# The scan's transposed matrices: transposing transfers in place of TensorE and ScalarE

## What was changed

`X0T` and `X1T` are written by transfers that SP issues with `transpose=True`, one per unit and weight (128x512 bf16, 128 KB), six in a beat, from SBUF to SBUF. The twelve PE transposes and ACT's copies of X0T go; the product `X1T` and its copies go. `X0` is now scaled on DVE in three instructions, one for each weight. `A` and `A1` wait for the transfer of their weight; before, `A` waited for one semaphore and `A1` for the copies. The lists of PE and ACT are reordered, `grads01` now ahead of `A1`, and the banks' parity changes from `A1` on. SP takes the store of the output four stages late, then the X1 transfers, the X0 transfers, and the loads.

```diff
--- before.py
+++ after.py
@@ -1674,10 +1674,12 @@
         total_ps, total_done = sem("total_ps"), sem("total_done")
         g_norm_done = sem("g_norm_done")
         X0_done = sem("X0_done")
-        X0T_ps, X0T_done = sem("X0T_ps"), sem("X0T_done")
+        X0T_in = [[sem(f"X0T_in{p}{k}") for k in range(3)] for p in range(UNITS)]
         A_ps, A_done, AA_ps, B_done = sem("A_ps"), sem("A_done"), sem("AA_ps"), sem("B_done")
         A1_ps, A1_done, AA1_ps, B1_done = sem("A1_ps"), sem("A1_done"), sem("AA1_ps"), sem("B1_done")
-        X1T_ps, X1T_done, X1_ps, X1_done = sem("X1T_ps"), sem("X1T_done"), sem("X1_ps"), sem("X1_done")
+        X1_ps, X1_done = sem("X1_ps"), sem("X1_done")
+        turns = sem("turns")
+        X1T_in = [[sem(f"X1T_in{p}{k}") for k in range(3)] for p in range(UNITS)]
         step_ps, wT_added = sem("step_ps"), sem("wT_added")
         w_squared, w_sums, w_roots, wT_done = (sem("w_squared"), sem("w_sums"), sem("w_roots"),
                                                sem("wT_done"))
@@ -1689,7 +1691,7 @@
 
 
 
-        FIRST_BANK = {"A": 0, "AA": 1, "X1T": 0, "X1": 1, "A1": 0, "AA1": 1, "step": 0, "w_turn": 0}
+        FIRST_BANK = {"A": 0, "AA": 1, "X1": 0, "A1": 1, "AA1": 0, "step": 1, "w_turn": 0}
 
         def bank_of(stage, u, k):
             return bank[u][(FIRST_BANK[stage] + k) % 2]
@@ -1750,20 +1752,19 @@
 
 
 
-        TENSOR_BEAT = (("step", 3, (2,)), ("AA", 2, (1, 2)), ("gates", 0), ("squares", 1), ("X1T", 2),
-                       ("X1", 2, (0,)), ("totals", 1), ("X1", 2, (1, 2)), ("A1", 2, (0, 1)),
-                       ("grads01", 0), ("A1", 2, (2,)), ("w_turn", 3, (0,)), ("AA1", 2, (0,)),
-                       ("w_turn", 3, (1,)), ("grads2", 0), ("AA1", 2, (1,)), ("w_turn", 3, (2,)),
-                       ("x0t", 1), ("AA1", 2, (2,)), ("q_in", 3), ("A", 1, (0, 1)), ("step", 2, (0, 1)),
-                       ("A", 1, (2,)), ("AA", 1, (0,)), ("q_out", 3))
-        SCALAR_BEAT = (("squares", 1), ("w_square", 3), ("gates", 0), ("X1T", 2), ("X1", 2),
-                       ("A1", 2, (0, 1)), ("grads01", 0), ("A1", 2, (2,)), ("w_turn", 3), ("x0t", 1),
-                       ("grads2", 0), ("q_in", 3), ("A", 1), ("q_out", 3))
+        TENSOR_BEAT = (("step", 3, (2,)), ("AA", 2, (1, 2)), ("gates", 0), ("squares", 1), ("X1", 2, (0, 1)),
+                       ("totals", 1), ("X1", 2, (2,)), ("grads01", 0), ("A1", 2, (0, 1)),
+                       ("w_turn", 3, (0,)), ("A1", 2, (2,)), ("w_turn", 3, (1,)), ("AA1", 2, (0,)),
+                       ("grads2", 0), ("AA1", 2, (1,)), ("w_turn", 3, (2,)), ("AA1", 2, (2,)), ("q_in", 3),
+                       ("A", 1, (0, 1)), ("step", 2, (0, 1)), ("A", 1, (2,)), ("AA", 1, (0,)), ("q_out", 3))
+        SCALAR_BEAT = (("squares", 1), ("w_square", 3), ("gates", 0), ("X1", 2), ("grads01", 0),
+                       ("A1", 2, (0, 1)), ("w_turn", 3, (0,)), ("A1", 2, (2,)), ("w_turn", 3, (1,)),
+                       ("grads2", 0), ("w_turn", 3, (2,)), ("q_in", 3), ("A", 1), ("q_out", 3))
         VECTOR_BEAT = (("step", 3, (0,)), ("AA", 2, (0,)), ("step", 3, (1, 2)), ("AA", 2, (1, 2)),
                        ("w_sum", 3), ("totals", 1), ("gates", 0), ("total_out", 1), ("slopes", 0),
                        ("w_scale", 3), ("scale_G", 1), ("AA1", 2), ("q_in", 3))
         POOL_BEAT = (("g_root", 2), ("gates", 0), ("w_root", 3))
-        SYNC_BEAT = (("next_kv", 0), ("next_q", 2), ("store", 2))
+        SYNC_BEAT = (("store", 4), ("x1t", 2, ALL), ("x0t", 1, ALL), ("next_kv", 0), ("next_q", 3))
 
         @block.sync
         def _(sp):
@@ -1798,7 +1799,19 @@
                 sp.wait_ge(o_done, n.once_credited)
                 sp.dma_start(o_out[n.row], o[:, u, :]).then_inc(o_stored[u], 16)
 
-            over_chunks(sp, {"next_kv": next_kv, "next_q": next_q, "store": store}, SYNC_BEAT)
+            def turned(given, of, into, done):
+                def stage(u, n, weights):
+                    for k in weights:
+                        sp.wait_ge(given, n.of[k])
+                        sp.sem_inc(turns, 1)
+                        sp.dma_start(into[u][:, k], of[u][:, k].rearrange("n h p -> n (h p)")
+                                     .rearrange("n (h p) -> n h p", p=P), transpose=True)\
+                            .then_inc(done[u][k], 16)
+                return stage
+
+            over_chunks(sp, {"next_kv": next_kv, "next_q": next_q, "store": store,
+                             "x0t": turned(X0_done, X0, X0T, X0T_in),
+                             "x1t": turned(X1_done, X1, X1T, X1T_in)}, SYNC_BEAT)
             for p in range(UNITS):
                 sp.wait_ge(o_stored[p], 16 * (CHUNKS + 1))
 
@@ -1858,11 +1871,6 @@
                 nc.scalar.activation(SQ[u].rearrange("p k h d -> p (k h d)"),
                                      G[u].rearrange("p k h d -> p (k h d)"), ACT.Square).then_inc(SQ_done, 1)
 
-            def x0t(u, n):
-                act.wait_ge(X0T_ps, n.once)
-                copy(X0T[u][:, 0:2].rearrange("p k h d -> p (k h d)"), bank[u][0][:, :].bitcast(BF16))
-                copy(X0T[u][:, 2], heads(bank[u][1][:, 0:BLK // 2].bitcast(BF16))).then_inc(X0T_done, 1)
-
             def each(name, ready, out, done, scale=1.0):
                 def stage(u, n, weights=ALL):
                     for k in weights:
@@ -1890,8 +1898,8 @@
                 act.sem_inc(o_stored[p], 16)
             act.wait_ge(w_norm2, 1)
             over_chunks(act, {
-                "gates": gates, "grads01": grads01, "grads2": grads2, "squares": squares, "x0t": x0t,
-                "A": each("A", A_ps, AH, A_done, RT), "X1T": each("X1T", X1T_ps, X1T, X1T_done),
+                "gates": gates, "grads01": grads01, "grads2": grads2, "squares": squares,
+                "A": each("A", A_ps, AH, A_done, RT),
                 "X1": each("X1", X1_ps, X1, X1_done), "A1": each("A1", A1_ps, AH, A1_done, RT * A_ * A_),
                 "w_square": w_square,
                 "w_turn": each("w_turn", w_ps, [w[:, u] for u in range(UNITS)], w_done),
@@ -1951,21 +1959,13 @@
                 pe.wait_ge(colsum_done, n.once)
                 mm(bank[u][1][:, 0:3 * HEADS], t.ones[:, :], small[:, u, COLSUM, :]).then_inc(total_ps, 1)
 
-            def x0t(u, n):
-                pe.wait_ge(X0_done, n.once)
-                for m in range(3 * HEADS):
-                    out = bank[u][m // 8][:, :].bitcast(BF16)
-                    ins = nc.tensor.transpose(out[:, m % 8 * P:(m % 8 + 1) * P],
-                                              X0[u][:, m // HEADS, m % HEADS, :], t.ident_bf[:, :])
-                ins.then_inc(X0T_ps, 1)
-
-            def product(name, given, given_all, left, right, ps, read, add=None):
+            def product(name, given, given_turned, left, right, ps, read, add=None):
 
 
                 def stage(u, n, weights=ALL):
                     for k in weights:
-                        if given_all is not None:
-                            pe.wait_ge(given_all, n.once)
+                        if given_turned is not None:
+                            pe.wait_ge(given_turned[u][k], n.dma[16])
                         if given is not None:
                             pe.wait_ge(given, n.of[min(k + 1, 2)])
                         if k == 2:
@@ -2013,12 +2013,11 @@
 
             over_chunks(pe, {
                 "gates": gates, "grads01": grads01, "grads2": grads2, "squares": squares,
-                "totals": totals, "x0t": x0t,
-                "A": product("A", None, X0T_done, X0T, X0T, A_ps, A_done),
+                "totals": totals,
+                "A": product("A", None, X0T_in, X0T, X0T, A_ps, A_done),
                 "AA": product("AA", A_done, None, AH, AH, AA_ps, B_done),
-                "X1T": product("X1T", B_done, None, X0, BH, X1T_ps, X1T_done, add=X0T),
-                "X1": product("X1", X1T_done, None, BH, X0, X1_ps, X1_done, add=X0),
-                "A1": product("A1", X1_done, None, X1T, X1T, A1_ps, A1_done),
+                "X1": product("X1", B_done, None, BH, X0, X1_ps, X1_done, add=X0),
+                "A1": product("A1", X1_done, X1T_in, X1T, X1T, A1_ps, A1_done),
                 "AA1": product("AA1", A1_done, None, AH, AH, AA1_ps, B1_done),
                 "step": product("step", B1_done, None, X1, BH, step_ps, wT_added, add=X1T),
                 "w_turn": w_turn, "q_in": q_in, "q_out": q_out}, TENSOR_BEAT, dmas=(16, 32))
@@ -2073,7 +2072,9 @@
                 dve.wait_ge(g_norm_done, n.once)
                 own.link(V.tensor_scalar(over, g_norm[:, u, :], 1e-7, None, ALU.add))
                 own.link(V.reciprocal(over, over))
-                V.tensor_tensor(flat(X0[u]), flat(G[u]), over_columns(over), ALU.mult).then_inc(X0_done, 1)
+                for k in ALL:
+                    over_k = over[:, k * HEADS:(k + 1) * HEADS].unsqueeze(2).to_broadcast([P, HEADS, P])
+                    V.tensor_tensor(X0[u][:, k], G[u][:, k], over_k, ALU.mult).then_inc(X0_done, 1)
 
```

## What the kernel has to compute

```python
def newtonschulz5(G, steps=2):
    a, b, c = (3.4445, -4.775, 2.0315)
    X = G.astype(jnp.bfloat16)
    X = X / (jnp.linalg.norm(X, axis=(1, 2), keepdims=True) + 1e-07)
    for _ in range(steps):
        A = X @ X.transpose(0, 2, 1)
        Bm = b * A + c * (A @ A)
        X = a * X + Bm @ X
    return X

def step(carry, inp):
    ...
    w1g = newtonschulz5(jnp.einsum('bch,bcd->bhd', hidden * lr1i, vi))
    w0g = newtonschulz5(jnp.einsum('bcd,bch->bdh', ki * lr0i, dgba))
    w2g = newtonschulz5(jnp.einsum('bcd,bch->bdh', ki * lr2i, dhbm))
    w1_ = w1_ + w1g
    ...
    oi = silu(qi @ w0_) * (qi @ w2_) @ w1_
```

## The kernel as it stood

| | |
|---|---|
| time, median of 3 (lowest, highest) | 2429.65 us (2427.64, 2430.38) |
| the profiled execution: its time, its span | 2426.75 us, 2425.0 us |
| share of the span busy: PE, DVE, ACT | 85%, 67%, 45% |
| scan: first gate product to last q product | 964.8 to 1582.1 us |
| one beat: the row-sum of the squared weights (L2095) starts at | 1268.63 and 1286.60 us |
| median us from issue to landing, 256 KB load and 259 KB load in the scan | 2.7, 2.8 |

### Its profile

The page is one execution under the profiler, slowest core; times in us unless marked ns, Lnnn a source line. Parts: engine busy times, 40 slices in busy tenths (PEclk is TensorE's granted clock), DMA queues, the critical chain, the costliest instruction groups (busy, mean ns, idle before and its releaser), DMA issues. The chain is left out here.

```text
span 2425.0 us, 46300 instructions
## 1 busy us (share of the span) xinstructions
PE 2066.4 (85%) x16082; PEld 1362.3 (56%) x16082; DVE 1616.0 (67%) x3675; ACT 1081.2 (45%) x1976; POOL 799.2 (33%) x645
## 2 busy tenths in 40 slices
PE   6979997779997884788989989745999997778999
PEld 3646664445654552577767767534555565445655
DVE  6766674445885674588888888733667674445886
ACT  3523232222322574588888888621342332222322
POOL 3535740002760442223233232221134760002661
PEclk9989999999998997799999999977999999999999
DMA  3560117773221245311111110051110117674120
GB/s 122 193 237 30 55 40 157 166 160 99 59 62 53 105 156 209 99 52 39 41 50 39 45 46 23 12 178 59 40 54 26 55 34 141 164 164 125 51 66 24
DMA packets 249560, 213.91 MB, mean 88 GB/s; under 512 B 154253, under 2 KB 213207, under 8 KB 249393
## 3 DMA queue, kind: packets, MB, share of 16 engines
q1 hardware_dynamic: 230960, 190.60, 27.1%
q0 software_dynamic: 18432, 21.07, 3.1%
HBM read 93.99 MB, written 113.34 MB: 85 GB/s over the span
## 5 line engine op out<-in xcount | busy, mean ns | idle before, releaser
L566 POOL DMA_INDIRECT ffn_arena<-ys,ffn_r_idx x192 | 205.9, 1073 | 549.8 <-DMA ys<-ffn_slot_temps 458.9
L650 ACT ACTIVATE ffn_sg<-ffn_g 128x512 f32<-128x512 f32 x240 | 143.1, 597 | 546.9 <-PE ffn_g L806 546.8
L1832 ACT ACTIVATE scan_arena<-scan_ps 128x512 bf16<-128x512 f32 (+4 forms) x640 | 329.4, 579 | 78.1 <-PE scan_ps L1903 50.5
L847 PE MATMUL ffn_out<-w_cut,ffn_h_hi 128*128 128x256 bf16 x1920 | 331.3, 275 | 23.2 <-DVE ffn_h_lo L1146 22.6
L806 PE MATMUL ffn_g<-ffn_x_hi,w_cut 128*128 128x512 bf16 x960 | 330.1, 385 | 5.5 <-ACT ffn_sg L650 3.1
L806 PE MATMUL ffn_u<-ffn_x_hi,w_cut 128*128 128x512 bf16 x960 | 327.2, 382 | 0.0
L1131 DVE TENSOR_TENSOR ffn_su<-ffn_sg,ffn_u 128x512 f32<-128x512 f32 x240 | 164.6, 686 | 223.3 <-PE ffn_u L806 206.6
L847 PE MATMUL ffn_out<-w_cut,ffn_h_lo 128*128 128x256 bf16 x960 | 263.6, 275 | 0.0
L1903 PE MATMUL scan_ps<-scan_arena 128*128 128x128 bf16 x2688 | 238.8, 220 | 13.5 <-ACT scan_arena L1832 9.5
L873 PE MATMUL ffn_u<-w_cut,ffn_arena 128*128 x1536 | 177.4, 251 | 84.1 <-issue 80.8
L847 PEld LDWEIGHTS ffn_out<-w_cut,ffn_h_hi 128*128 128x128 bf16 x1920 | 187.1, 98 | 99.6 <-DVE ffn_h_lo L1146 18.9
(11 more groups left out here) (258 smaller groups left out, 3859.3 us busy)
## 6 DMA issues: line engine op xcount, KB each, us to landing
ys<-ffn_slot_temps SPq DMA_DIRECT2D x128, 256.0 KB, 2.6
xs<-ffn_arena SPq DMA_DIRECT2D x32, 512.0 KB, 9.1
cols<-qkv_cols SPq DMA_DIRECT2D x8, 1536.0 KB, 5.3
ffn_slot_temps<-ffn_w_dram SPq DMA_DIRECT2D x12, 768.0 KB, 4.9
rows<-qkv_rows SPq DMA_DIRECT2D x8, 1036.0 KB, 8.2
scan_rows<-rows SPq DMA_DIRECT2D x32, 259.0 KB, 2.9
scan_cols<-cols SPq DMA_DIRECT2D x32, 256.0 KB, 2.7
ffn_slot_temps<-down_s_dram SPq DMA_DIRECT2D x16, 384.0 KB, 4.5
```

Of the source, the lines that this page charges most:

```text
L566: pool.indirect_dma_start(back[:, k % 2, j, :], None, ys, bass.IndirectOffsetOnAxis(ap=s.idx[:, k, j:j + 1], axis=0), bounds_check=SLOTS - ...
L650: nc.scalar.activation(sg[:, f % 2, :], g_ps[f % 2][:, :], ACT.Silu)\
L847: ins = nc.tensor.matmul(out_ps[tt // 2][:, tt % 2, :], hp, wp[:, cols], start=(f == 0 and n == 0 and tt % 2 == 0), stop=(f == FT - 1 and ...
L1832: return nc.scalar.activation(out, in_, ACT.Copy, scale=scale)
```

## Timing with the edit

Change in run time: +3.0%.

The kernel with transposing transfers took 2501.81 us (2501.32 to 2503.62, 4 runs), the kernel before 2428.64 us in the same comparison (2427.30 to 2430.38, 4 runs): the ratio is 1.0302, 95% interval 1.0284 to 1.0320, 73 us slower. The profiled execution spans 2499.5 us. The scan's products run from 963.3 to 1654.8 us, where they ran from 964.8 to 1582.1 us: 691.5 us for 617.3, 74 us more. The whole loss lies in the scan.

The account below looks back on a forecast made before the run. No engine alone sets the pace of the 18 us beat; VectorE, at 15.6 us, would become the limit. A step half a microsecond sooner plus a shorter q gate wait saves 0.6 us, over 33 beats about 20 us: 2410 us, range 2375 to 2500.

Parts of the forecast that it names:

- 2.2 us less work on TensorE makes room for a beat up to 2.3 us shorter: Scan beat: TensorE loses 2.2 of 16.2 us, VectorE at 15.6 us becomes the limit, beat falls 2.3 us at most.
- ScalarE is relieved of 3.8 us: Scan beat: the change takes about 3.8 us of copies from ScalarE, busy 15.3 us in a beat.
- VectorE's wait at the q gate: Scan beat, q gate: VectorE's 1.5 us wait shortens, helping the beat lose 0.6 us or a little more.
- the beat's other durations stay: Scan beat: unstated assumption that all other durations remain as in the kernel before, a term put at nothing.
- the X1 transfers hide behind the gradients' products: Scan beat: X1 transfers can start before the gradients' products, which wait for VectorE anyway at 1273.54, so they hide.
- the X0 transfers stand on the path: Scan beat, ahead of A: 3 to 3.5 us per queued transfer, A fed at about 1281, VectorE's step half a microsecond sooner.
- the strongest way to a slower kernel: Scan: six transfers queue, 5 to 6 us to second landing, beat grows 1.5 us, 2480 us or more; chance of slower 0.40.

## Afterwards

### Why the prediction was wrong

**The main cause of the measured outcome.** The change took away TensorE products that had filled time in which TensorE waits for VectorE. TensorE then stood still for 2.10 us ahead of the gradients' products (and for 1.54 us shortly before), the granted clock fell from 1.00 to 0.50 (1.2 GHz) for some 6 us of the 20.5 us beat read, and the products after it took up to 1.7 times as long. With eight thrown-away 128x512 products in that gap and nothing else changed, the clock over the scan rose from 0.83 to 0.99 and the time fell from 2501.8 to 2456.4 us: 45 of the 73 us. That the removed products had held the clock is seen from two kernels without transfers, both with the gradients' products early, as in the kernel after. With the transposed X1 still made by products, TensorE waited 0.94 us ahead of the gradients and the clock was 1.00; with those products and the transposes left out it waited 2.10 us and the clock was 0.84. (The two also differ in smaller moves of the lists.) The Trainium skill tells, in "TensorE: Matmul & The Clock Gate", section "HAM oscillation — how this bites in real kernels", of a matmul kernel whose wait for data, some 3 to 5 us, comes again ahead of each tile, so that every tile starts at the low clock. The trace agrees in kind, with 0.50 behind the wait of each beat read, but here the waits were shorter, 1.54 and 2.10 us, with 0.85 us of products between them.

**The second part is the order.** The new lists put the products of the gradients ahead of A1 (the X X^T of the second Newton-Schulz step), which gives A1's transfers time to land. That swap alone, made on TensorE and ScalarE in the kernel before, cost 31 us (2429.25 to 2460.20 us) with the clock at 1.00: A1 and its copies then lie behind the gradients, TensorE waited 1.22 us for those copies, and VectorE's last sum for AA1 (the square of A1) waited 0.65 us for TensorE. 45 and 31 make 76 for the 73 measured; that the two simply add was not shown, and the lists' smaller moves were not tested alone. Swapped back with the transfers in and nothing else changed, it left 2500.72 us, with 1.11 and 0.80 us of waiting for transfers and the clock still at 0.50. With the old order and ten thrown-away products a beat, which held the clock, the kernel took 2447.13 us: with transfers and the clock held, the old order is only 9 us faster than the new one with its eight (2456.4 us), and A1 waits for its transfers in it.

**Step by step.**

- That 2.2 us less work on TensorE makes room for a beat up to 2.3 us shorter, of which 0.6 us or more would be seen: this step failed. The work went, but other waits had covered it. The transposes ran ahead of AA1's third weight, and that product can't start before VectorE has done its first sum for AA1, which follows the 1.76 us scaling. The products of the transposed X1 ran ahead of the gradients' products, which start when VectorE has made their operands, 4.91 us after the squared weights' row-sum starts in the kernel before and 4.83 us after it in the kernel after. With transposes, X1T products and transfers all left out, the order as before, ten thrown-away products to hold the clock and no fall of it in the beat read, TensorE waits 1.40 us for VectorE ahead of AA1's third weight, and the beat takes 18.11 us for the 18.03 of before.
- That ScalarE is relieved of 3.8 us: no row stands under the figure. The copies that went took 3.4 us a beat in the kernel before (51.7 us for X0T in 32 beats, and three of X1T in each beat at 0.60 us). No term of the forecast time hung on it.
- That VectorE's wait at the q gate, where it needs ScalarE's sigmoid of the q products, gets shorter: it failed for the same reason. That wait, 1.52 us before, was 2.19 us after, and 1.51 us with clock and order restored. It is made by the chain from VectorE's own sum through AA1, the q products (1.95 us) and ScalarE's sigmoid, and none of that went.
- That the beat's other durations stay: this was not said but taken for granted, a term put at nothing, and it was the costliest miss. The clock read 1.00 in the kernel before, and each product was priced at that clock although TensorE was about to stand still for longer. The first eight products of the gradients went from 0.72 to 1.23 us.
- That the X1 transfers hide behind the gradients' products, for which TensorE would wait anyway: true of their wait, as TensorE waited for none in the beat read, but only by the new order, whose price of 31 us the prediction left out although the diff shows it. The row that it read, the products at 1273.54, shows no idle time of TensorE in front; the wait there came with the change.
- That the X0 transfers stand on the path, at 3 to 3.5 us each: mis-sized, and wrong for most beats of this kernel. They landed in 2.4 us from their issue (a plain 128 KB store: 1.7 us), and TensorE waited for no transfer between 1100 and 1460 us. Without any transfer, in the new order, the kernel was 4 us faster (2497.72 us): that is all that their latency and traffic cost there. The Trainium skill, "Advanced Engine Details and Errata", section "X-Bar Transpose (TRN2)", calls transposing transfers on trn2 as fast as regular ones. Here, one of 128 KB from SBUF to SBUF landed 0.7 us later than a plain store of 128 KB.
- That the strongest way to a slower kernel is slow, queued transfers: the wrong rival. It gave 2480 us or more and so lay on the measured side, but by luck, as its mechanism did not occur: the six transfers of a beat landed in 2.4 us each at the median, 4.2 us at most.

**What stays open.** Of the 18 us that remain with clock and order restored, the trace places 14 in the scan: its first four beats are 1.7 us longer each and its last three full ones 1.1 to 1.5 us, with waits of up to 2.0 us for transfers, and those between are 0.2 us longer. What the transfers alone cost in the old order was not measured, since the kernel without them lost its clock in many beats (2457.62 us), and the ten extra products may have a share in the 18 us. It also stays open why the clock fell in some beats of that kernel and not in others.

### What to carry to other kernels

Before work is taken off an engine, find what ends the wait right behind it: if another engine's result does, the work was free, and its removal gives nothing (here 18.11 us a beat for 18.03). If the engine is TensorE, ask as well how long it will stand still in the new schedule, and don't price its products at the clock of the old one. When a change brings a new order of stages to hide a latency, price the order by itself; here a swap of two entries, on TensorE and on ScalarE, cost 31 us.

### What was not expected of the hardware

- Idle waits of TensorE alone don't tell whether the clock falls. With transposes, X1T products and transfers left out and ten extra products in each beat, the same 1.40 us wait was followed by a beat of 18.11 us at clock 1.00 and by one of 19.67 us whose q products took 2.40 us instead of 1.95.
- More work made a kernel faster twice: eight extra products a beat gave 45 us, and of the two kernels with ten extra products the one that had six transfers more in each beat was the faster (2447.13 for 2457.62 us, clock 1.00 for 0.95 in the scan).
- SyncE's queue took 1.19 us to issue one transposing transfer of 128 KB, against 0.35 us for the plain store, in the kernel after:

```profile
1269.94 1.19 SPq L1807 DMA_TRANSPOSE scan_arena<-scan_arena  x1
...
1276.70 0.35 SPq L1800 DMA_DIRECT2D o<-scan_o  x1
```
